# First layer of a two-layer graph network: three of 16 gather tiles taken from an on-chip copy of x with one-hot matmuls, and scan terms of 512 columns

### What does this kernel compute?

```python
def _L0_gnn_ref(hn, src, dst):
    msgs = hn[src]
    sums = jax.ops.segment_sum(msgs, dst, num_segments=N_NODES)
    deg = jax.ops.segment_sum(jnp.ones((dst.shape[0],)), dst, num_segments=N_NODES)
    return jnp.where(deg[:, None] > 0, sums / jnp.maximum(deg[:, None], 1.0), 0.0)
...
x = _layernorm(x + _L0_gnn_ref(x, src, dst), axis=-1)
x = _layernorm(x + _L1_gnn_ref(x, edge_weight, edge_attr_3, edge_index, w1, b1, w2, b2), axis=-1)
```

### What does the change do?

In layer 0 the last three tiles of each batch are no longer gathered by DMA; 13 are. `x` is kept on chip as three bf16 arrays (`parts`: high, middle and low part) whose sum is exact. The source node's number is split into a partition, one of seven blocks, and one of 14 places in a block (`split_src`, once). For each batch TensorE spreads the codes of partition and block over the partitions (`rows`), VectorE turns them into one-hots (`hot_s`), TensorE multiplies them with 7 blocks of 448 columns in three parts for each of three tiles (63 matmuls into `found`), and VectorE picks the place with a second one-hot (`select`: three products and one reduction into `terms0`). The scan terms lose their carried column (512 wide, not 544): VectorE adds the carried value to the first term in both layers, where ScalarE copied it in layer 1.

```diff
+GT = 3
+DT = T - GT
+BL = 7
+LN = NPP // BL
...
-        terms = [sb(f"terms{k}", [P, D, T + 1]) for k in range(2)]
-        masks = [sb(f"masks{k}", [P, D, T + 1]) for k in range(2)]
-        runs = [sb(f"runs{k}", [P, D, T + 1]) for k in range(2)]
+        terms = [sb(f"terms{k}", [P, D, T]) for k in range(2)]
+        masks = [sb(f"masks{k}", [P, D, T]) for k in range(2)]
+        runs = [sb(f"runs{k}", [P, D, T]) for k in range(2)]
...
+        parts = [room[:, :].bitcast(BF16) for room in (rest_f, inv_len, w_sb)]
+        hot_s = [room[:, 0:GT * BL * P // 2].bitcast(BF16).rearrange("p (g a e) -> p g a e", g=GT, a=BL) for room in hid]
+        chosen = prod[0][:, :, :, :, :].rearrange("p a b c d -> p (a b c d)")[:, 0:GT * LN * D].rearrange(
+            "p (g l f) -> p g l f", g=GT, l=LN)
...
-        terms0 = [ps_r[:, 0, 1:3, :].rearrange("p b x -> p (b x)")[:, 0:D * (T + 1)].rearrange("p (f t) -> p f t", t=T + 1),
-                  ps_m[:, :, :].rearrange("p b x -> p (b x)")[:, 0:D * (T + 1)].rearrange("p (f t) -> p f t", t=T + 1)]
+        terms0 = [bank.rearrange("p (f t) -> p f t", t=T) for bank in (ps_r[:, 0, 1, :], ps_m[:, 0, :])]
+
+        rows = ps_r[:, 0, 2, 0:GT * P]
+        found = [bank[:, 0:LN * D] for bank in (ps_r[:, 1, 0, :], ps_r[:, 1, 2, :], ps_m[:, 1, :])]
...
-                            pool.wait_ge(got1_landed[k], 16 * T * (2 * i + q))
+                            pool.wait_ge(got1_landed[k], 16 * DT * (2 * i + q))
                         pool.sem_inc(pool_go, 1)
-                        for t in range(T):
+                        for t in range(DT):
...
             def take_terms(landed, slot, k):
                 act.wait_ge(got1_landed[slot], landed)
-                act.copy(terms0[k][:, :, 1:T + 1], got_deep[slot].rearrange("p t f -> p f t")
+                act.copy(terms0[k][:, :, 0:DT], got_deep[slot][:, 0:DT, :].rearrange("p t f -> p f t")
                          ).then_inc(terms1_ready, 1)
...
-                act.copy(terms[1 - k][:, :, 0:1], runs[k][:, :, T:T + 1]).then_inc(carried, 1)
...
+            def count(b, k, first, last):
+                pe.wait_ge(hot_ready, b + 1)
+                for t in range(T):
+                    mm = pe.matmul(counts, hot_p[k][:, t, :], hot_j[k][:, t, :],
+                                   start=(first and t == 0), stop=(last and t == T - 1),
+                                   skip_group_check=True)
+                mm.then_inc(hot_counted, 1)
+
+            def spread_codes(b):
+
+                if not isinstance(b, int) or b > 0:
+                    pe.wait_ge(hot_s_ready, b)
+                for g in range(GT):
+                    one = bass.ds(b * GT + g, 1)
+                    pe.matmul(rows[:, g * P:(g + 1) * P], code_a[:, one].to_broadcast([P, P]), ident_b[:, :],
+                              start=True, stop=False)
+                    mm = pe.matmul(rows[:, g * P:(g + 1) * P], code_r[:, one].to_broadcast([P, P]), ident_b[:, :],
+                                   start=False, stop=True)
+                mm.then_inc(rows_ready, 1)
+
+            def find(b, k):
+
+                pe.wait_ge(hot_s_ready, b + 1)
+                for g in range(GT):
+                    if not isinstance(b, int) or b > 0:
+                        pe.wait_ge(selected, GT * (b - 1) + g + 1)
+                    for a in range(BL):
+                        for n, part in enumerate(parts):
+                            mm = pe.matmul(found[g], hot_s[k][:, g, a, :], part[:, a * LN * D:(a + 1) * LN * D],
+                                           start=(a == 0 and n == 0), stop=(a == BL - 1 and n == 2))
+                    mm.then_inc(found_ready, 1)
+
+            def layer0(i, first, last):
                 for k in range(2):
-                    pe.wait_ge(hot_ready, 2 * i + k + 1)
-                    for t in range(T):
-                        mm = pe.matmul(counts, hot_p[k][:, t, :], hot_j[k][:, t, :],
-                                       start=(first and k == 0 and t == 0), stop=(last and k == 1 and t == T - 1),
-                                       skip_group_check=True)
-                    mm.then_inc(hot_counted, 1)
-
-            count(0, True, False)
+                    b = 2 * i + k
+                    spread_codes(b + 1)
+                    find(b, k)
+                    count(b, k, first and k == 0, last and k == 1)
+
+            pe.wait_ge(codes_ready, 4)
+            spread_codes(0)
+            pe.wait_ge(parts_ready, 3)
+            layer0(0, True, False)
             with pe.Fori(1, PAIRS - 1) as i:
-                count(i, False, False)
-            count(PAIRS - 1, False, True)
+                layer0(i, False, False)
+            layer0(PAIRS - 1, False, True)
...
+                dve.tensor_copy(hi, x_flat).then_inc(parts_ready, 1)
+                dve.wait_ge(parts_ready, 1)
+                s.mark(dve.tensor_tensor(left, x_flat, hi, ALU.subtract))
+                s.settle()
+                dve.tensor_copy(mid, left).then_inc(parts_ready, 1)
+                dve.wait_ge(parts_ready, 2)
+                dve.tensor_tensor(lo, left, mid, ALU.subtract).then_inc(parts_ready, 1)
...
+            def make_hot_s(b, k):
+
+                if not isinstance(b, int) or b > 1:
+                    dve.wait_ge(found_ready, GT * (b - 1))
+                dve.wait_ge(rows_ready, b + 1)
+                dve.tensor_tensor(hot_s[k].rearrange("p g a e -> p a g e"),
+                                  spread(rows.rearrange("p (g e) -> p g e", g=GT), 1, BL),
+                                  block_row[:, :].unsqueeze(2).unsqueeze(3).to_broadcast([P, BL, GT, P]),
+                                  ALU.is_equal).then_inc(hot_s_ready, 1)
+
+            def select(b, k):
+
+                for g in range(GT):
+                    dve.wait_ge(found_ready, GT * b + g + 1)
+                    dve.tensor_tensor(chosen[:, g], found[g].rearrange("p (l f) -> p l f", f=D),
+                                      spread(hot_l[:, g, :], 2, D), ALU.mult).then_inc(selected, 1)
+                dve.wait_ge(selected, GT * (b + 1))
+                dve.wait_ge(terms1_ready, b + 1)
+                s.mark(dve.tensor_reduce(terms0[k][:, :, DT:T].rearrange("p f g -> p g f"),
+                                         chosen.rearrange("p g l f -> p g f l"), AX.X, ALU.add))
+                s.settle()
...
-                s.mark(dve.tensor_copy(terms0[k][:, :, 0:1], runs[1 - k][:, :, T:T + 1]))
-                s.settle()
+                carry(b, k, terms0[k])
                 scan_terms(k, terms0[k])
+
+            def carry(b, k, added):
+                s.mark(dve.scalar_tensor_tensor(added[:, :, 0], runs[1 - k][:, :, T - 1], same[:, bass.ds(b * T, 1)],
+                                                added[:, :, 0], ALU.mult, ALU.add))
+                s.settle()
...
+                    s.mark(dve.tensor_tensor(hot_l[:, :, :], spread(iota[:, 0:LN], 1, GT),
+                                             spread(code_l[:, bass.ds(b * GT, GT)], 2, LN), ALU.is_equal))
+                    make_hot_s(b + 1, 1 - k)
+                    s.settle()
                     if not (first and k == 0):
                         dve.wait_ge(scanned, b)
-                    dve.wait_ge(terms1_ready, b + 1)
+                    select(b, k)
...
+            split_x()
+            dve.wait_ge(parts_ready, 3)
+            dve.wait_ge(codes_ready, 4)
+            make_hot_s(0, 0)
...
-                if not isinstance(b, int) or b > 0:
-                    dve.wait_ge(carried, b)
                 dve.wait_ge(runs_turned, BATCHES + b - 1)
+                dve.wait_ge(scanned, BATCHES + b)
+                carry(b, k, terms[k])
                 scan_terms(k, terms[k][:, :, :])
 
```

More of the change, by code:

```diff
@@ L50 @@
 C_A2 = 3.0 / 8.0
-STEPS = {"layer0": 4, "layer1": 14}
+STEPS = {"layer0": 8, "layer1": 16}
 class Steps:
@@ L124, in build_program @@
         pos = sb("pos", [P, NPP], I32)
+        ident_b = sb("ident_b", [P, P], BF16)
+        block_row_i = sb("block_row_i", [P, BL], I32)
+        block_row = sb("block_row", [P, BL])
+        code_a = sb("code_a", [P, (BATCHES + 1) * GT], BF16)
+        code_r = sb("code_r", [P, (BATCHES + 1) * GT], BF16)
+        code_l = sb("code_l", [P, (BATCHES + 1) * GT], BF16)
+        hot_l = sb("hot_l", [P, GT, LN])
         w2_sb = sb("w2_sb", [P, RD])
@@ L186, in build_program @@
         small = span_room[:, SPAN * 9:SPAN * 14].rearrange("p (c t) -> p c t", t=SPAN)
+        parts = [room[:, :].bitcast(BF16) for room in (rest_f, inv_len, w_sb)]
+        hot_s = [room[:, 0:GT * BL * P // 2].bitcast(BF16).rearrange("p (g a e) -> p g a e", g=GT, a=BL) for room in hid]
+        chosen = prod[0][:, :, :, :, :].rearrange("p a b c d -> p (a b c d)")[:, 0:GT * LN * D].rearrange(
+            "p (g l f) -> p g l f", g=GT, l=LN)
+        split_room = [prod[1][:, :, :, :, :].rearrange("p a b c d -> p (a b c d)")[:, n * GT * BATCHES:(n + 1) * GT * BATCHES]
```

(86 more changed lines are left out.)

### What does the profiler show before the change?

How to read it: one execution, slowest core, us unless ns; L and a number is a source line. 1 busy time by engine, 2 the same in 40 slices (tenths; PEclk the granted TensorE clock), 3 DMA queues, 4 the chain that set the end, 5 groups by cost and what they waited for, 6 DMA issues and landing times. The chain is left out here.

```text
span 5415.0 us, 36322 instructions
## 1 busy us (share of the span) xinstructions
PE 2313.1 (43%) x10405; PEld 1657.2 (31%) x10405; DVE 2684.4 (50%) x3111; ACT 821.9 (15%) x1332; POOL 3465.1 (64%) x3343
## 2 busy tenths in 40 slices
PE   0000000000000000113877777877778787777732
PEld 0000000000000000113555555555555555555522
DVE  6112123121323221514866777776777676776733
ACT  1000011011111110200222222221222221222200
POOL 6775675667666666463776676766676676666542
PEclk9999999999999999998989998998999898999865
DMA  3000011011100101100211111111112121111100
GB/s 80 21 18 26 20 26 33 17 31 25 32 23 25 31 23 27 31 16 22 48 45 44 44 45 44 45 45 44 44 45 50 40 49 38 44 44 44 43 19 14
DMA packets 179134, 190.03 MB, mean 35 GB/s; under 512 B 62610, under 2 KB 146213, under 8 KB 172583
## 3 DMA queue, kind: packets, MB, share of 16 engines
q1 hardware_dynamic: 72486, 134.98, 8.9%
q0 software_dynamic: 106624, 54.80, 6.0%
HBM read 126.92 MB, written 62.61 MB: 35 GB/s over the span
## 5 line engine op out<-in xcount | busy, mean ns | idle before, releaser
L523 POOL DMA_INDIRECT got<-x_d,idx x1568 | 1761.8, 1124 | 951.3 <-issue 502.6
L754 PE MATMUL ps_r<-wc,hid 128*128 128x256 f32 x3136 | 1031.4, 412 | 511.2 <-ACT hid L627 310.7
L696 PE MATMUL ps_r<-hot_j,hot_p 128*128 128x98 bf16 x1568 | 145.8, 282 | 2107.8 <-issue 1190.9
L842 DVE TENSOR_TENSOR hot_p<-ps_r,dst_p 128x2048 bf16<-128x2048 f32 x98 | 223.7, 2283 | 1622.1 <-remote 1425.5
L1236 DVE TENSOR_TENSOR prod<-ps_r,f_along 128x1024 f32<-128x1024 f32 x392 | 479.0, 1222 | 719.3 <-remote 549.7
L696 PEld LDWEIGHTS ps_r<-hot_j,hot_p 128*128 128x128 bf16 x1568 | 124.9, 141 | 2128.7 <-issue 1227.2
L754 PEld LDWEIGHTS ps_r<-wc,hid 128*128 128x128 f32 x3136 | 533.0, 207 | 699.6 <-issue 567.6
L756 PEld LDWEIGHTS ps_r<-wc,hid 128*128 128x128 f32 x3136 | 641.5, 205 | 123.1 <-issue 22.8
L756 PE MATMUL ps_r<-wc,hid 128*128 128x128 f32 x3136 | 643.3, 288 | 22.3 <-issue 22.0
L483 POOL DMA_INDIRECT f_along<-in_x_dram,idx_deep x448 | 427.1, 953 | 262.4 <-issue 136.3
L483 POOL DMA_INDIRECT got<-in_x_dram,idx_deep x448 | 439.3, 981 | 226.6 <-issue 172.8
(11 more groups left out here) (149 smaller groups left out, 2358.1 us busy)
## 6 DMA issues: line engine op xcount, KB each, us to landing
run_d<-runs_t SPq DMA_DIRECT2D x196, 256.0 KB
hid<-weight_t SPq DMA_DIRECT2D x98, 512.0 KB
got<-x_d,idx POOLq DMA_INDIRECT x1568
got<-in_x_dram,idx_deep POOLq DMA_INDIRECT x448
f_along<-in_x_dram,idx_deep POOLq DMA_INDIRECT x448
f_across<-in_x_dram,idx_deep POOLq DMA_INDIRECT x448
frame_d<-x_sb SPq DMA_DIRECT2D x7, 1008.0 KB
frame<-frame_d SPq DMA_DIRECT2D x98, 72.0 KB
```

The costliest lines, as they stand in the source:

```text
L523: pool.indirect_dma_start(got[k][:, t, :], None, x1_d, bass.IndirectOffsetOnAxis(ap=idx[k][:, t:t + 1], axis=0)).then_inc(got2_landed[k], 16)
L696: mm = pe.matmul(counts, hot_p[k][:, t, :], hot_j[k][:, t, :], start=(first and k == 0 and t == 0), stop=(last and k == 1 and t == T - 1), ...
L754: pe.matmul(ps_r[:, g % 2, t // 2, 256 * (t % 2):256 * (t % 2) + 256], h, wc[:, 0:256], start=True, stop=True)
L842: s.mark(dve.tensor_tensor(hot_p[k][:, :, :], spread(iota, 1, T), spread(dst_p[:, cut], 2, P), ALU.is_equal))
```

### What were the times without the change?

| | value |
|---|---|
| time, median of 3 runs | 5439.44 us (5420.63 to 5440.36) |
| the profiled execution's own time | 5416.74 us |
| its span | 5415.0 us |
| busy share: GpSimd, VectorE, TensorE, ScalarE | 64%, 50%, 43%, 15% |
| `x[src]` gathers of layer 0 | 1568 |
| `x1[src]` gathers of layer 1 | 1568 |

### What did the forecast say?

GpSimd's issue of gathers was taken to bound layer 0: 16.3 us plus a 4.5 us stall, some 20.8 us a batch, saves 205 us; less 10 to 20 us for splits and carry, about 5240 us, range 4850 to 5870 us.

### What happened to the run time?

New time over old: 1.0954, so slower.

The kernel became slower: 5934.68 us (median of 10 runs, 5923.36 to 6010.89) against 5438.94 us (10 runs, 5373.56 to 5458.0), a ratio of 1.0954 (95% interval 1.0903 to 1.1006). The profiled execution after took 5953.56 us, its span 5951.8 us.

A forecast was written before the change was run, and what follows sets the result against it.

The forecast's parts named there:

- The saving on gathers: Layer 0, GpSimd's issue: 13 gathers instead of 16 save 3.7 us a batch, 367 us over 98 batches, if the stalls stay.
- The added work: Layer 0: VectorE's 5.5 us a batch become about 12; TensorE's 63 matmuls, 0.2 us each, take 12.6 us, hidden.
- the stall of GpSimd in each batch: Layer 0: GpSimd's stalls grow from 2.9 to about 4.5 us a batch, giving some 20.8 us a batch, 205 us saved.
- The slower way that the prediction named: Layer 0: at 0.41 us each, 63 matmuls take 26 us, TensorE sets the pace, time near 5870 us; no chance given.
- The carry: Layer 1: the carry on VectorE, together with the splits ahead of layer 0, may cost 10 to 20 us.

### Why was the prediction wrong?

The prediction was 5240 us: three gathers less would save 3.7 us a batch in layer 0, TensorE's matmuls and VectorE's one-hots would hide beside GpSimd's 16.3 us of issue, and moving the carry would cost next to nothing. The kernel took 5934.68 us; in the profiled executions 355 us were lost in layer 0 and 183 us in layer 1.

- **Main cause.** While GpSimd issues gathers back to back, TensorE is held up: its matmuls come 0.7 to 2.8 us apart instead of 0.19, and its signals to the other engines up to 31 us late. VectorE waits for these signals. So the added work does not run beside the gathers but takes turns with them. In the changed kernel GpSimd issued 26 gathers in 32 us, TensorE spent 28 us of each pair of batches on some 16 matmuls that waited for nothing, and GpSimd then waited about 20.6 us for the others: 26.3 us a batch, where 22.8 was the time before. Two runs show it. With one gather a batch instead of 13 and all the added work, a batch took 13.7 us, and the kernel 4865.6 us. With all 13 gathers but two pauses in each batch, a batch took 20.3 us, and the kernel 5342.94 us, against 5934.68 us without the pauses. In both, none of TensorE's recorded signals from 400 us to the end of layer 0 came over 5 us late.
- **The saving on gathers was right.** With 13 gathers and nothing added, a batch took 19.1 us and the kernel 5015.3 us, 406 us less than before; 367 us had been forecast.
- **The added work was priced about right.** TensorE's matmuls of 448 columns are 0.19 us apart at a granted clock of 1.00; 0.2 us had been assumed. VectorE's instructions take 13 us a batch; 12 had been forecast, and the difference is mostly the reduction, 2.5 us instead of 1.5.
- **The step that failed** is the stall of GpSimd in each batch: 2.9 us before, and let grow to about 4.5 us because VectorE would catch up more slowly after each long idle. It grew to 10 us. The profile before had shown VectorE standing 38.73 us before `hot_p`, though the degree count that it waits for had ended at least 38.6 us earlier. That was taken for slack into which work can be put. It was a wait for TensorE's signal that the count was done, and that signal is recorded only 0.13 us before `hot_p` started. With 5.5 us of work a batch VectorE made up for it in the pauses and in the first 15 to 31 us of the later long bursts. With 13 us it could not, and the 63 matmuls went to TensorE, the engine that is held.
- **The slower way that the prediction named** (0.41 us a matmul, so that TensorE sets the pace, 5870 us) is near the time by accident and is not what happened. Nearly all intervals of 0.37 us come just behind a hold, before the granted clock is back from 0.50 to 1.00.
- **The carry was mis-sized.** The move of layer 1's carry to VectorE, with the one-time splits of `x` and of the node numbers, had been given 10 to 20 us. The kernel before with the 512-column terms and that carry, and nothing else of the change, took 5641.03 us, about 220 us more; without the carry operation in layer 1 it took 5417.54 us, almost nothing more. The operation takes 0.3 us, but a batch of layer 1 took 29.2 us with it, 26.3 without it and 27.0 in the kernel before. With pauses between GpSimd's gathers in layer 1, and the operation in place, the time was 5424.41 us, and late signals of TensorE fell from 104 of 376 to 4 of 418. That points to the same hold; how much of the carry's cost goes through it is not shown, since the pauses were not tried without the carry.

What stays open is what, in the chip, holds TensorE, and whether its work or only the report of it is late. The runs show that gathers issued without pause bring it about and that short waits for their landing lift it. Whether the issue on GpSimd or the traffic of the gathers does it was not tried, nor whether the recording of the profile takes part.

### What carries over to other kernels?

An engine that idles though its inputs seem ready is not free capacity. Find out whose signal it waits for, whether that signal came late, and what else is running in those stretches before work is put there, and price the new work by the time left between them. Where GpSimd issues many indirect DMAs in a row, try a wait for landing after every few; here it gave back 592 us in the changed kernel (one run), while it made GpSimd's own work longer. A 0.3 us instruction in a chain that waits for late signals can cost several times its length, here 2 to 3 us.

### What did the runs show of the hardware?

- In the changed kernel, from 8.5 to 9.3 us into a burst of 26 gathers, TensorE's independent matmuls came mostly 0.7, 1.4, 2.1 or 2.8 us apart (650 of 684 slow intervals lie within 0.06 us of a multiple of 0.70) instead of 0.19. VectorE stood still for 13 to 23 us, mostly 21 to 23, waiting for TensorE. Both went on 2 to 5 us after the last issue, with one exception.
- A hold need not last as long as the burst, nor begin at a fixed time in it. In the kernel before, VectorE first stood still 15 to 31 us into a burst of 48 to 112 gathers, and inside the opening burst of 336 a signal came through, and VectorE did one batch, every 45 us.
- SyncE is slowed in the same bursts, though its loop instructions read no tile: from 9 us into a burst to 3 us behind it, 98 of 211 of its register and branch instructions took over 0.3 us, outside none of 123. Lines of its loop (duration ns min/median/max), in the changed kernel:

```profile
L393 SPq ALU_OP  x49: 14/684/1398, 234.9 to 2650.8; - x49
L393 SPq COMPARE_BRANCH  x49: 15/704/1423, 235.6 to 2650.8; - x49
```

  and in the same kernel with one gather a batch instead of 13:

```profile
L393 SPq ALU_OP  x49: 32/37/39, 187.6 to 1491.1; - x49
L393 SPq COMPARE_BRANCH  x49: 40/45/53, 187.7 to 1491.2; - x49
```

- So it is no lock between VectorE and GpSimd alone. The Trainium skill ("SBUF — State Buffer", "Who interferes with whom") has a shared port of those two as the only contention and says that TensorE and ScalarE wait for no one. ScalarE's signals were on time in this trace, but TensorE did come to wait, for what is not shown; that this port is at work in the hold is not shown by any run here.
- Nothing shows that it is the loop of 170 matmuls being loaded anew at each turn. With the gathers left out the same loop ran without a slow interval from its third batch on. From 400 to 2600 us of the changed kernel, 85 batches, the instruction queue carried five packets:

```profile
q14 instruction: 5, 0.04, 0.0%
```

  And in the kernel before, VectorE stood still for over 12 us about as often before the first batch of a turn of its loop (21 times) as before the second (23). The Trainium skill ("Runtime: NRT & Kernel Launch", "Instruction fetch mechanics") warns of a stall for fetching instructions behind a branch; no run here shows one.
